# A 3x3 convolution in aligned row pairs and 64x64 quarters, inside a kernel of normalization, convolution and matching pursuit

**Trace summary.** One profiled execution on the slowest core, in us unless ns is written; L12 is line 12 of the kernel. 1 busy time (PEld: TensorE's weight loads), 2 busy tenths in 40 slices (PEclk: granted clock), 3 DMA queues, 4 the chain that ended last, 5 costly groups with the idle time before them and its releaser, 6 DMA issues.

```text
span 3980.5 us, 32387 instructions
## 1 busy us (share of the span) xinstructions
PE 3384.8 (85%) x7952; PEld 1495.5 (38%) x7952; DVE 2664.2 (67%) x6852; ACT 2379.4 (60%) x3795; POOL 1893.0 (48%) x1861
## 2 busy tenths in 40 slices
PE   6897789899898989899998989999998989984626
PEld 3343334344343434344443434344443434431202
DVE  2036767767786777767786776768776776777761
ACT  3435566665767566666766566666756666555433
POOL 0015444555454554555555554555455455554541
PEclk8998899999999999999999999999999999996758
DMA  2323333433434243433434243333434244232212
GB/s 107 127 92 105 106 102 86 147 97 111 123 126 135 71 137 97 141 95 117 124 126 125 70 136 102 120 105 124 135 117 127 62 146 108 84 85 53 69 38 43
DMA packets 131020, 419.70 MB, mean 105 GB/s; under 512 B 55696, under 2 KB 55952, under 8 KB 106128
## 3 DMA queue, kind: packets, MB, share of 16 engines
q0 software_dynamic: 91136, 202.10, 20.4%
q1 hardware_dynamic: 39696, 215.53, 15.0%
HBM read 281.18 MB, written 136.31 MB: 105 GB/s over the span
## 4 chain that ended last, share of the span: by engine, by line
PE 30%; DVE 24%; ACT 17%; issue 15%; another core or an unknown queue 7%; POOL 4%; DMA 1%; ACTq 0%; DVEq 0%; POOLq 0%
PE gen_ps L818 11%; PE conv_ps L847 11%; PE gen_ps L809 8%; DVE u L735 4%; DVE idx L633 4%; ACT away L447 3%; POOL v L396 3%; DVE top L616 3%; DVE ce L558 3%; ACT hot L454 3%; ACT score L523 2%; DVE h L743 2%; ACT z L476 2%; ACT xa L288 2%
## 5 line engine op out<-in xcount | busy, mean ns | idle before, releaser
L396 POOL DMA_INDIRECT v<-gram_rows,cell x1280 | 1284.3, 1003 | 1142.8 <-DVE cell L639 777.0
L847 PE MATMUL conv_ps<-xh,wc 128*128 128x512 f32 x3072 | 1368.4, 600 | 121.6 <-ACT xa L494 79.9
L809 PE MATMUL gen_ps<-ct,dt 128*128 128x512 f32 x2048 | 1006.0, 644 | 133.6 <-ACT rb L464 70.1
L818 PE MATMUL gen_ps<-dn,z 128*128 128x512 f32 x2048 | 912.1, 601 | 60.7 <-ACT z L476 24.4
L847 PEld LDWEIGHTS conv_ps<-xh,wc 128*128 128x128 f32 x3072 | 580.0, 191 | 879.8 <-issue 879.3
L403 POOL DMA_INDIRECT u<-marked_rows,chosen x512 | 544.1, 1063 | 445.4 <-DVE chosen L643 292.1
L809 PEld LDWEIGHTS gen_ps<-ct,dt 128*128 128x128 f32 x2048 | 412.6, 207 | 648.6 <-issue 610.0
L616 DVE MAX8 top<-score 128x8 f32<-128x512 f32 x640 | 414.8, 689 | 314.2 <-ACT score L523 255.6
L818 PEld LDWEIGHTS gen_ps<-dn,z 128*128 128x128 f32 x2048 | 392.3, 193 | 548.1 <-issue 500.7
L735 DVE SCALAR_TENSOR_TENSOR u<-u,nl 128x512 f32<-128x512 f32 x768 | 527.2, 747 | 17.3 <-DMA u<-marked_rows,chosen 13.2
L464 ACT ACTIVATE rb<-gen_ps 128x512 f32<-128x512 f32 x256 | 278.4, 1091 | 432.9 <-remote 229.1
(11 more groups left out here) (96 smaller groups left out, 1537.6 us busy)
## 6 DMA issues: line engine op xcount, KB each, us to landing
xh<-x_skewed SPq DMA_DIRECT2D x128, 585.0 KB
xa<-x_pairs SPq DMA_DIRECT2D x64, 1024.0 KB, 5.8
y_rows<-xa SPq DMA_DIRECT2D x64, 1024.0 KB
y_rows<-rb POOLq DMA_DIRECT2D x64, 1024.0 KB
v<-gram_rows,cell POOLq DMA_INDIRECT x1280
u<-marked_rows,chosen POOLq DMA_INDIRECT x512
dn<-atoms SPq DMA_DIRECT2D x1, 2048.0 KB, 7.9
gram_rows<-u SPq DMA_DIRECT2D x4, 256.0 KB, 2.0
```

The costliest lines, as they stand in the source:

```text
L396: pool.indirect_dma_start(v[:, g, k - 1, j, t:t + 1], None, cells, bass.IndirectOffsetOnAxis(ap=cell[:, g, k // (KMAX - 1), j, t:t + 1], a ...
L809: last = pe.matmul(to[:], dt_[:, a, d, :], ct[:, a, :], start=(a == 0), stop=(a == NA - 1))
L818: last = pe.matmul(to[:], z[:, t % 2, d // PATCH, d % PATCH, :], dn[:, d, :], start=(d == 0), stop=(d == ND - 1))
L847: last = pe.matmul(conv_ps[:, n], wc[:, m, :], xh[:, c % RING, n * CP + row:n * CP + row + CP, tap:tap + W], start=(m == 0), stop=(m == NT ...
```

**Starting point.**

- time, median of 3 runs (lowest to highest): 3968.88 us (3966.65 to 3974.53)
- the profiled execution: its own time, its span: 3982.35 us, 3980.5 us
- TensorE matmul busy: 3384.8 us, 85% of the span
- TensorE weight load busy: 1495.5 us, 38%
- VectorE busy: 2664.2 us, 67%
- ScalarE busy: 2379.4 us, 60%
- GpSimd busy: 1893.0 us, 48%
- mean granted TensorE clock: 0.928

**Task.**

```python
x = x + circular_conv3x3(_gn(x), weight)          # by FFT in the reference
v = _gn(x)
D = dictionary / (norm(dictionary, axis=0) + 1e-10)
X = patches(v, 4, 4).T                            # 1024 x (1024 patches per image)
# batch_omp, 5 greedy steps per patch
G = D.T @ D + 1e-5 * eye(512)
h_bar = (D.T @ X).T
h = h_bar
for k in range(1, 6):
    index = argmax(abs(h * ~mask))
    mask[index] = True
    # one more row of the Cholesky factor L from G[I, index], then
    x_stack = solve(L.T, solve(L, h_bar[I]))
    h = h_bar - x_stack @ G[I]
x = x + unpatch(D @ coeffs)
```

**Change tried.** The rows of the convolution's input are loaded as the same pairs (even, odd) as the output. For each of the two phases `a` (output pairs of even and of odd number) three dense 128x128x512 matmuls apply the taps between the two rows of a pair; the row above and the row below reach only one of the two output rows each, by 64x64 matmuls of 512 columns (`wq`), four for each tap, each with its own quarter of the array. For the second phase the two rows of a pair stand in exchanged halves of the output's partitions; the dictionary and the result are exchanged on the host to suit. `convolve` now fills the two halves of `conv_ps` by phase. In the search, `best`, `key` and the `ranked` steps are gone: the winner of step k is `top8[:, :, k]`, since the marked winners of earlier steps stand ahead of it; some small instructions change order. The coefficient rows of two tiles are summed by turns (`ce`), and the one-hot rows come in that order. `VECTOR_PLAN`, `SCALAR_PLAN`, `ADD_PLAN`, `BANKS` and the order of TensorE's calls in `period` are laid out anew (not shown in full).

```diff
-RROWS = 2 * CP + 1
-HROWS = PAIRS + 1
+RROWS = 2 * CP + 2
+HROWS = PAIRS + 2
...
-        taps = sb("taps", [P, NTAP, P])
-        wc = sb("wc", [P, NTAP, P])
+        taps = sb("taps", [P, TAPS, 3 * CIN])
+        wc = sb("wc", [P, TAPS, 3 * CIN])
+        wq = sb("wq", [P, TAPS, CIN])
...
-            eng.dma_start(xh[:, r % RING], skewed[image][:, 2 * CP * r:2 * CP * r + RROWS, :])\
+            eng.dma_start(xh[:, r % RING], paired[image][:, 2 * CP * r:2 * CP * r + RROWS, :])\
...
-            return xa[par][:].rearrange("p (g a h) w -> p g h a w", g=GROUPS, a=PHASES)[:, g, CP * n:CP * (n + 1)]
-        def turns(sums_):
-            return sums_[:].rearrange("p n (h a) w -> p (n h) a w", a=PHASES)
+            return xa[par][:].rearrange("p (g a h) w -> p g a h w", g=GROUPS, a=PHASES)[:, g, :, CP * n:CP * (n + 1)]
...
-                    m = (g * T + t) * (KMAX - 1) + j - 1
+                    m = (g * T + t - t % 2) * (KMAX - 1) + 2 * (j - 1) + t % 2
...
-                    act.activation(swept(par, c), turns(conv_ps), ACT.Identity, bias=shift[:, 0:1],
+                    act.activation(swept(par, c), conv_ps[:], ACT.Identity, bias=shift[:, 0:1],
...
-                    g, t = a
+                    g, pair = a
                     img = i - back
-                    n = g * T + t
-                    place = n % CE_RING
+                    first = g * T + 2 * pair
                     for j in range(KMAX):
-                        coef = xc[:, g, j, t:t + 1]
-                        if j == 0:
-                            if t == 0:
-                                dve.wait_ge(solve_step, at(img, GROUPS * SOLVE, (g + 1) * SOLVE))
-                            if not (img == 0 and n < CE_RING):
-                                dve.wait_ge(ce_turned, at(img, TILES, n - CE_RING + 1))
-                            dve.tensor_scalar(ce[:, place, :], count[:], which[:, img % 2, g, 0, t:t + 1], coef,
-                                              ALU.is_equal, ALU.mult).then_inc(ce_step, 1)
-                        else:
-                            m = n * (KMAX - 1) + j - 1
-                            dve.wait_ge(hot_step, at(img, 2 * TILES * (KMAX - 1), 2 * m + 2))
-                            dve.wait_ge(ce_step, at(img, TILES * KMAX, n * KMAX + j))
-                            dve.scalar_tensor_tensor(ce[:, place, :], hot[:, m % HOT_RING, :], coef, ce[:, place, :],
-                                                     ALU.mult, ALU.add).then_inc(ce_step, 1)
+                        for n in (first, first + 1):
+                            t, place = n % T, n % CE_RING
+                            coef = xc[:, g, j, t:t + 1]
+                            if j == 0:
+                                if t == 0:
+                                    dve.wait_ge(solve_step, at(img, GROUPS * SOLVE, (g + 1) * SOLVE))
+                                if not (img == 0 and n < CE_RING):
+                                    dve.wait_ge(ce_turned, at(img, TILES, n - CE_RING + 1))
+                                dve.tensor_scalar(ce[:, place, :], count[:], which[:, img % 2, g, 0, t:t + 1], coef,
+                                                  ALU.is_equal, ALU.mult).then_inc(ce_step, 1)
+                            else:
+                                m = first * (KMAX - 1) + 2 * (j - 1) + t % 2
+                                dve.wait_ge(hot_step, at(img, 2 * TILES * (KMAX - 1), 2 * m + 2))
+                                dve.wait_ge(ce_step, at(img, TILES * KMAX, first * KMAX + 2 * (j - 1) + t % 2 + 1))
+                                dve.scalar_tensor_tensor(ce[:, place, :], hot[:, m % HOT_RING, :], coef, ce[:, place, :],
+                                                         ALU.mult, ALU.add).then_inc(ce_step, 1)
...
-                        dve.tensor_scalar(wc[:].rearrange("p a c -> p (a c)"), taps[:].rearrange("p a c -> p (a c)"),
-                                          fac[par][:, 0, 0:1], None, ALU.mult).then_inc(weights_ready, 1)
-                        dve.wait_ge(weights_ready, at(i, 3, 1))
-                        for s_ in range(2):
-                            middle = wc[CIN * (1 - s_):CIN * (2 - s_), s_ * TAPS + 1, CIN * s_:CIN * (s_ + 1)]
-                            same = ident[CIN * (1 - s_):CIN * (2 - s_), CIN * (1 - s_):CIN * (2 - s_)]
-                            dve.tensor_tensor(middle, middle, same, ALU.add).then_inc(weights_ready, 1)
+                        scale = fac[par][:, 0, 0:1]
+                        dve.tensor_scalar(wc[:, :, CIN:], taps[:, :, 0:P], scale, None, ALU.mult).then_inc(weights_ready, 1)
+                        dve.tensor_scalar(wc[:, :, 0:CIN], taps[:, :, CIN:P], scale, None, ALU.mult).then_inc(weights_ready, 1)
+                        dve.tensor_scalar(wq[:], taps[:, :, P:], scale, None, ALU.mult).then_inc(weights_ready, 1)
+                        dve.wait_ge(weights_ready, at(i, 5, 2))
+                        even = wc[0:CIN, 1].rearrange("p (b c) -> p b c", c=CIN)[:, 0:3:2]
+                        dve.tensor_tensor(even, even, ident[0:CIN, 0:CIN].unsqueeze(1).to_broadcast([CIN, 2, CIN]), ALU.add)\
+                            .then_inc(weights_ready, 1)
+                        odd = wc[CIN:P, 1, CIN:P]
+                        dve.tensor_tensor(odd, odd, ident[CIN:P, CIN:P], ALU.add).then_inc(weights_ready, 1)
...
+                if searched:
+                    before, step, image = searched[-1]
+                    dve.wait_ge(signed[before], at(image, 2 * KMAX, 2 * step + 2))
+                searched.append((g, k, img))
                 for t in range(T):
                     dve.wait_ge(score_ready[g], at(img, STEPS, k * T + t + 1))
                     dve.max(top8[:, t, :], score[t % 2][:]).then_inc(top_found[g], 1)
                 between(2)
-                if k == 0:
-                    dve.wait_ge(top_found[g], at(img, STEPS, T))
-                    dve.tensor_copy(best[:, g, :], top8[:, :, 0]).then_inc(ranked[g], 1)
-                else:
-                    dve.wait_ge(top_found[g], at(img, STEPS, (k + 1) * T))
-                    dve.scalar_tensor_tensor(key[:], top8[:], LIMIT, top8[:], ALU.is_lt, ALU.mult).then_inc(ranked[g], 1)
-                    dve.wait_ge(ranked[g], at(img, RANKED, 2 * k))
-                    dve.tensor_reduce(best[:, g, :], key[:], axis=AX.X, op=ALU.max).then_inc(ranked[g], 1)
-                dve.wait_ge(ranked[g], at(img, RANKED, 2 * k + 1))
-                dve.tensor_tensor(h[:, g * T:(g + 1) * T, ATOMS:HW], best[:, g, :].unsqueeze(2).to_broadcast([P, T, 8]),
+                dve.wait_ge(top_found[g], at(img, STEPS, (k + 1) * T))
+                dve.tensor_tensor(h[:, g * T:(g + 1) * T, ATOMS:HW], top8[:, :, k:k + 1].to_broadcast([P, T, 8]),
                                   plus_minus[:].unsqueeze(1).to_broadcast([P, T, 8]), ALU.mult).then_inc(aimed[g], 1)
...
-                    pe.wait_ge(weights_ready, at(i, 3, 3))
+                    pe.wait_ge(weights_ready, at(i, 5, 5))
                 pe.wait_ge(rows_loaded[c % RING], at(i, 16 * ROUNDS // RING, 16 * (c // RING + 1)))
                 if not (i == 0 and c == 0):
                     pe.wait_ge(x1_ready, at(i, ROUNDS, c))
-                for n in range(2):
-                    for m in range(NTAP):
-                        row, tap = divmod(m, TAPS)
-                        last = pe.matmul(conv_ps[:, n], wc[:, m, :],
-                                         xh[:, c % RING, n * CP + row:n * CP + row + CP, tap:tap + W],
-                                         start=(m == 0), stop=(m == NTAP - 1))
+                rows = xh[:, c % RING]
+                for a in range(PHASES):
+                    for tap in range(TAPS):
+                        pe.matmul(conv_ps[:, a], wc[:, tap, a * CIN:a * CIN + P], rows[:, a + 1:a + 2 * CP:2, tap:tap + W],
+                                  start=(tap == 0), stop=False)
+                for tap in range(TAPS):
+                    for a in range(PHASES):
+                        first, second = slice(0, CIN), slice(CIN, P)
+                        above, below = (first, second) if a == 0 else (second, first)
+                        pe.matmul(conv_ps[above, a], wq[second, tap, :], rows[second, a:a + 2 * CP - 1:2, tap:tap + W],
+                                  start=False, stop=(tap == TAPS - 1))
+                        last = pe.matmul(conv_ps[below, a], wq[first, tap, :], rows[first, a + 2:a + 2 * CP + 1:2, tap:tap + W],
+                                         start=False, stop=(tap == TAPS - 1))
...
-        "x_skewed": np.ascontiguousarray(x[:, :, rows][..., cols].transpose(0, 2, 1, 3, 4)).reshape(images, P, HROWS, COLS),
+        "x_paired": np.ascontiguousarray(x[:, :, rows][..., cols].transpose(0, 2, 1, 3, 4)).reshape(images, P, HROWS, COLS),
...
-        "atoms": np.ascontiguousarray(dictionary.reshape(CIN, 2, 2, PATCH, ATOMS).transpose(2, 0, 1, 3, 4))
-                   .reshape(P, ND, ATOMS),
```

(119 more changed lines are left out.)

**After the run.** The edit cost 6.4% of the run time.

The changed kernel took 4229.53 us (median of 9 runs, 4216.79 to 4238.69) against 3970.29 us for the kernel before (10 runs, 3963.01 to 3985.58): the ratio is 1.0642, 95% interval 1.0622 to 1.0662. It is slower by 259 us; 3760 us was forecast.

The account below looks back on a forecast made before the run. TensorE was taken to bound the steady part; 3968.9 less 180 us for the convolution and 30 us for VectorE's steps gave 3759 us, forecast as 3760 us, range 3650 to 3985.

Parts of the forecast that it names:

- TensorE bounds the steady part: Steady part: TensorE busy 210.36 of 230 us, so 180 of the convolution's 230 us saving was kept as gain.
- The cost of the quarters: Convolution round: 24 records of 64x64 quarters taken at 3.5 us, so 1.8 us less per round, 230 us in all.
- The rival that was named: Convolution: quarters run two at a time, 0.15 us drain per shape change, VectorE wins nothing: 4007 us; slower 0.20.
- The steps on VectorE: Search and coefficient sums: fewer small instructions, about 4 us per image, and sums by turns against 94.3 us waits; 30 us credited.

**Why the prediction was wrong.**

**The main cause.** The change also lays the order of every engine's work anew, which the prediction put at nothing, and the new order loses more than the shorter convolution wins. With the old convolution and everything else changed the kernel took 4388.9 us against 4192.3 us for the kernel before (ratio 1.0491, 1.0416 to 1.0566); with the new convolution alone it took 4146.3 us against the same 4192.3 us (0.9902, 0.9874 to 0.9929). Two variants of the changed kernel, one with a dense matmul last in each round and one with the coefficient rows summed tile by tile, took 4262.8 and 4273.4 us on that chip, 117 and 127 us more than the new convolution alone. The rest of the change (the new order, with a shorter search in it) is thus the loss and the convolution is not. Most of the loss shows only beside bursts of gathers on GpSimd, which fetches up to 16 cells of the Gram matrix in a search step, one gather each, and then four rows. With these bursts cut to one cell a step in both kernels, the changed one was 26 us slower (3661.9 against 3635.6 us), and not 255 us (4228.2 against 3972.9 us, run beside them).

**How it loses.** Two kinds of wait carry it. One comes with the order itself: TensorE's transposes of the coefficients need their PSUM tile (`ct_ps`) free, and ScalarE's copy of the transposes before now stands behind more evacuations, statistics and one-hot rows. TensorE waited 421.5 us for that copy, before 72.2 us. The wait follows the order and not the convolution: with the old convolution in the new order it was 352.3 us, with the new convolution in the old order 78.2 us. With the bursts of gathers cut to one gather of a cell per step it was 339.5 us in the changed kernel, 85.0 us in the kernel before, and 83.9 us with the new convolution in the old order; the times were 3661.9, 3635.6 and 3494.9 us. So the new convolution is worth 141 us there, and the rest of the change costs 167 us.

The other kind goes with the bursts of gathers. Cutting them took 337 us from the kernel before (3972.9 less 3635.6) and 566 us from the changed one (4228.2 less 3661.9). In the changed kernel the waits of ScalarE that end in nothing recorded ("remote") sum to 547 us, before to 299 us, and with few gathers there are none. Of the 255 us between the kernels, 229 us go with the bursts and 26 us are left without them. That these 229 us belong to the order is not shown. With the new convolution in the old order the waits of this kind were as long (637 us), and with the old convolution in the new order too (594 us). Both ran on a chip on which the kernel before took 4192.3 us, and its waits there were not recorded. The new convolution won 46 us there, with bursts, and 141 us without them on other chips. How much of the 229 us is the late increments and how much the longer way of the search through its gathers was not separated, since the cut takes both away; nor was any one plan, or the shorter search, put back by itself.

**The step that failed: "TensorE bounds the steady part".** It was busy 210.36 us of a stretch of 230, and the prediction took 180 of the 230 us that the convolution was to save as a gain of the whole kernel, with no term for the new order of work. TensorE's busy time did fall by 232 us (3384.8 to 3152.5). Its idle time grew by 485 us: 4232.9 less 3152.5 is 1080.4 us, 3980.5 less 3384.8 is 595.7 us. The idle time before the transposes grew most, from 172.7 to 527.9 us, and before the matmuls of the reconstruction it grew from 133.6 to 282.5 us. In place of a gain of 180 us, the new convolution alone brought 46 us (141 us without the bursts). In place of nothing, the rest of the change cost 197 us with the old convolution (167 us without the bursts). The fall of 232 us agrees with the 230 us of the sum by luck: a round takes 2.47 us less and not 1.8, which is 316 us for 128 rounds, and dearer records took back the difference. The dense matmuls of the convolution cost 34 us more than the same number before, the correlations 36 us and the transposes 15 us.

**The cost of the quarters.** It was put at 3.5 us a round, between 2.7 us for four at a time and 5.3 us for two. The trace shows 2.8 us: four records start within 0.02 us, in six sets 0.43 to 0.48 us apart. The Trainium skill ("TensorEngine Tiling (Array Packing)", Key Properties) says that tiles of the array work in parallel; the trace agrees with these starts. The loads did not bind: a 64x64 weight load took 131 to 132 ns, where half of 191 ns was guessed, and still six sets followed without a gap. The whole round takes 8.07 us instead of 10.54 us. This step was right in kind and too careful in size.

**The rival that was named** (the two records of one matmul must follow each other, so quarters run two at a time, and the array drains at each change of shape: 4007 us) had the side and not the mechanism: the records of different quarters start by turns, four within 0.02 us. The Trainium skill ("TensorE: Matmul & The Clock Gate", Part 3) says that matmuls start in program order; the trace of starts does not contradict it, and two at a time does not follow from it here. A drain at the change of shape fits in the 8.07 us: 12 dense records and six sets at 0.43 us would be 7.7 us, so the two changes of a round cost at most 0.35 us, where the rival had 0.30 us.

**The steps on VectorE** (30 us from fewer small instructions and from sums by turns). VectorE's busy time did fall, from 2664.2 to 2576.5 us, and the whole became slower all the same; no run had the shorter search or the sums alone in the old order, so what they are worth is not known. The 94.3 us of waits that the sums by turns were to attack became 481.0 us. Summing tile by tile at the same places left 432.2 us of waits for one-hot rows and 4273.4 us, so the turns are not the main cause; the additions wait for ScalarE, which makes the rows.

**The clock.** No term of the sum had it. In the steady part the granted clock fell from 0.96 to between 0.87 and 0.88, and TensorE stands more between its matmuls. After a wait of 6.18 us the twelve dense records of a round took 7.18 us at a granted clock of 0.75, and without a wait 5.33 us at 1.00. The clock has two levels, 2.4 and 1.2 GHz; 0.87 is the mean of stretches that hold both, and the 7.18 us hold some of the lower one. The timeline of the changed kernel:

```profile
1385.03 5.33 PE L843 MATMUL conv_ps<-xh,wc 128*128 128x512 f32 x12
...
1399.28 7.18 PE L843 MATMUL conv_ps<-xh,wc 128*128 128x512 f32 x12 [6.18 <-ACT xa L486]
```

The dense matmuls as a whole cost 718.0 us for 1536 records, 467 ns each, where 445 ns each were paid before. That is 34 us, and the correlations cost 36 us more. The pair of rounds suggests that this follows from the standing and adds to it; no run separates the two.

**What to carry to other kernels.**

Where the engines hold each other through single buffers and fixed orders, a busy share of 91% does not make an engine the bound: before a busy time is taken off the period, find for each of its waits which engine's order it hangs on, and cost a new order as a change of its own. Change the operation first in the old order and lay out the order again after measuring; here that would have shown a ratio of 0.9902 for the new convolution alone and 1.0491 for the rest. A guess from these traces, which no run tried: keep waits for TensorE's increments from standing ahead of work that others need while GpSimd issues a burst of gathers.

**What the runs showed of the hardware.**

While GpSimd issues indirect gathers one behind another (about 1.25 us from one to the next), increments of the other engines can come late. A chain of small instructions of VectorE, each waiting for the one before, steps every 1.40 us in a burst and until some 3 us after its last issue (1437.82 us); then every 0.70 us, and from 1443.02 us on every 0.2 us. The same instruction (`v<-v,tmp_last`, 128x12, 32 times) made VectorE stand 34.1 us in all in the kernel before, and 1.3 us with one gather of a cell per step. The timeline of VectorE in the kernel before:

```profile
1433.91 0.17 DVE L659 TENSOR_TENSOR v<-v,tmp_last 128x8 f32<-128x8 f32 x1 [1.22 <-DVE tmp_last L656]
1435.31 0.20 DVE L656 TENSOR_TENSOR tmp_last<-nl,v 128x4 f32<-128x4 f32 x1 [1.23 <-DVE v L659]
1436.71 0.17 DVE L659 TENSOR_TENSOR v<-v,tmp_last 128x4 f32<-128x4 f32 x1 [1.20 <-DVE tmp_last L656]
...
1443.64 0.18 DVE L717 TENSOR_TENSOR xc<-xc,tmp 128x16 f32<-128x16 f32 x1
1443.85 0.17 DVE L714 TENSOR_TENSOR tmp<-nl,xc 128x12 f32<-128x12 f32 x1
```

An increment of TensorE can stay out 8.6 us, in the round shown until 3.3 us after the last gather was issued, and then two engines that wait for it start at the same 1314.33 us. It strikes dense matmuls and quarters alike (217.5 us of the evacuation's waits with a dense matmul last in the round, 207.7 us with a quarter last), and with one gather of a cell per step it is gone. Not every increment in a burst is late, and what decides it is open. The second surprise is that the same kernel before took 4192 us in one set of runs and 3970 to 3979 us in three others, while the changed kernel took 4228 and 4230 us in two of these three; in the set with 4192 us neither the changed kernel was run nor a profile of the kernel before taken.
